# Routing each tile inside the pipeline instead of all tiles after it: a scratch region per expert and a table of slot tiles

## The diff under test

Each tile is now routed inside the pipeline, in stages that follow its second attention: `b` = i-6 gives the statistics, `r` = i-7 normalises, transposes and makes the logits, `d` = i-8 chooses the expert, ranks the tile's tokens and scatters them. The pipeline has two more iterations (LAG 8 for 6). Each expert owns a fixed region of `CAP` = 1664 rows in the scratch, so a slot is the expert's base, plus the running count over earlier tiles (`hsum`, summed by the same matmul that ranks), plus the rank. At the end the counts give, for each of the 20 slot tiles, an owner and an address; the read loop looks the address up. The scattered row shrinks to 196 numbers (raw row, probability, id, mean, reciprocal root), and the expert stage normalises rows after reading (`normalise`). Filling the scratch is split into 15 transfers during the first stage. `w2` is waited for only ahead of the first second-layer matmul, and the expert biases are loaded behind it.

```diff
-R_H, R_P, R_ID, ROW = D, 2 * D, 2 * D + 1, 2 * D + 2
+R_P, R_ID, R_M, R_S, ROW = D, D + 1, D + 2, D + 3, D + 4
+CAP = NT * TT // 128 * 128
...
-        LEAD, LAG = 4, 6
+        LEAD, LAG = 4, 8
...
             sp.wait_ge(S["hattn1"], NT)
-            sp.dma_start(eb2[:], bcast("e_b2", eb2)).then_inc(S["moe_in"], 16)
             for e in range(E):
-                sp.dma_start(w2[:, e, :, :], io["e_w2"][:, e, :, :]).then_inc(S["moe_in"], 16)
-
+                sp.dma_start(w2[:, e, :, :], io["e_w2"][:, e, :, :]).then_inc(S["w2_in"], 16)
+            sp.dma_start(eb2[:], bcast("e_b2", eb2)).then_inc(S["w2_in"], 16)
+
+            def load_slots(j, q):
+                row = nc.sync.value_load(address[0:1, bass.ds(j, 1)], min_val=0, max_val=E * CAP)
+                sp.dma_start(xg[q][:], xs[bass.ds(row, 128), :]).then_inc(xg_in[q], 16)
+
+            sp.wait_ge(S["address_ready"], 1)
             sp.wait_ge(S["scat_done"], 16 * NT)
...
+            def router_root(t):
+                pool.wait_ge(S["r_stat"], t + 1)
+                step(g.tensor_tensor(mrow[:, t, R_S:R_S + 1], mrow[:, t, R_S:R_S + 1], eps[:TT, 0:1], ALU.add))
+                g.tensor_tensor(mrow[:, t, R_S:R_S + 1], mrow[:, t, R_S:R_S + 1], mhalf[:TT, 0:1], ALU.pow).then_inc(S["r_root"], 1)
+
+            def scatter(t):
+                pool.wait_ge(S["r_root"], t + 1)
+                pool.wait_ge(S["slot_ready"], t + 1)
+                pool.wait_ge(S["prob_ready"], t + 1)
...
+                g.indirect_dma_start(out=xs, out_offset=bass.IndirectOffsetOnAxis(ap=slot[:, t:t + 1], axis=0),
+                                     in_=mrow[:, t, :], in_offset=None).then_inc(S["scat_done"], 16)
...
+                if has(b):
+                    router_root(b)
+                if has(d):
+                    scatter(d)
...
+            def rank(t):
+                after(pe, "hot_ready", t + 1)
+                after(pe, "hattn1", t + 2)
+                after(pe, "slot_ready", t)
+                after(pe, "qx_ready0", t + 11)
+                mm(rank_ps, tri[:, 0, :], hot[t % 2][:], start=True, stop=False)
+                mm(rank_ps, tri[:, 1, :], hsum[t % 2][:], start=False, stop=True).then_inc(S["rk_ready"], 1)
+
+            def turn_router(t):
+                after(pe, "rt_norm", t + 1)
+                after(pe, "oT_evac1", t + 1)
+                after(pe, "rt_evac", t)
+                for c in range(2):
+                    m = tr(rT_ps[:, c * TT:(c + 1) * TT], xr[t % 2][:, c * KC:(c + 1) * KC], ident[:TT, :TT])
+                m.then_inc(S["rt_tr"], 1)
+
+            def logits(t):
+                after(pe, "rt_evac", t + 1)
+                after(pe, "lg_evac", t)
+                for c in range(2):
+                    m = mm(lg_ps, mxT[t % 2][0:KC + c, c, :], wr[0:KC + c, c, :], start=(c == 0), stop=(c == 1))
+                m.then_inc(S["lg_ready"], 1)
...
                 if has(q):
                     turn_quant(q)
+                if has(d):
+                    rank(d)
                 if has(a + 3):
                     queries_keys0(a + 3)
...
                 if has(b + 3):
                     queries_keys1(b + 3)
+                if has(r):
+                    turn_router(r)
                 if has(b):
                     turn_heads(1, b)
...
                 if has(b):
                     project1(b)
+                if has(r):
+                    logits(r)
...
+            def choose(t):
+
+                u = t % 2
+                after(dve, "lg_evac", t + 1)
+                after(dve, "lex_ready", t - 1)
+                step(v.tensor_reduce(lmax[u][:], lgs[u][:], AX.X, ALU.max))
+                v.tensor_scalar(lsh[u][:], lgs[u][:], lmax[u][:, 0:1], None, ALU.subtract).then_inc(S["lsh_ready"], 1)
+                after(dve, "lsh_ready", t + 1)
+                step(v.scalar_tensor_tensor(cand[u][:], lsh[u][:], 0.0, rev[:], ALU.is_ge, ALU.mult))
+                step(v.tensor_reduce(cmax[u][:], cand[u][:], AX.X, ALU.max))
+                after(dve, "rk_ready", t)
+                step(v.tensor_tensor(hot[u][:], cand[u][:], view(cmax[u][:], [[0, E]]), ALU.is_equal))
+                v.tensor_tensor(hsum[1 - u][:], hsum[u][:], hot[u][:], ALU.add).then_inc(S["hot_ready"], 1)
+
+            def place(t):
+
+                u = t % 2
+                after(dve, "rk_ready", t + 1)
+                after(dve, "qk_ready0", t + 12)
+                step(v.tensor_tensor(slotw[u][:], rank_ps, hot[u][:], ALU.mult))
+                step(v.tensor_reduce(slotf[u][:], slotw[u][:], AX.X, ALU.add))
+                v.tensor_copy(slot[:, t:t + 1], slotf[u][:]).then_inc(S["slot_ready"], 1)
...
                 if has(b + 1) and has(a):
                     shifted(b + 1)
+                if has(d):
+                    choose(d)
                 if has(a + 3):
                     head_squares(a + 3)
+                if has(r):
+                    router_norm(r)
+                if has(d):
+                    place(d)
...
                 if has(b):
                     residual(1, b)
                     router_stats(b)
+                if has(d):
+                    probability(d)
...
+            def normalise(j, q):
+                dve.wait_ge(xg_in[q], 4 * (j - q) + 16)
...
+                v.tensor_scalar(xnr[q % 2][:], xg[q][:, 0:D], xg[q][:, R_M:R_M + 1], xg[q][:, R_S:R_S + 1],
+                                ALU.subtract, ALU.mult).then_inc(S["xn_ready"], 1)
```

More of the change, by code:

```diff
@@ L92, in build @@
         warm = sb("warm", [128, 1])
-        mmv = sb("mmv", [TT, NT, 2])
+        hsum0 = sb("hsum0", [TT, E])
+        ecap = sb("ecap", [TT, E])
         tick = sb("tick", [1, 1])
@@ L143, in build @@
         w1 = sb("w1", [KC + 1, E, 2, FF])
+        pair = lambda name, shape, dt=F32: [sb(f"{name}{u}", shape, dt) for u in range(2)]
+        mrow = sb("mrow", [TT, NT, ROW])
+        xr = pair("xr", [TT, D])
+        mxT = pair("mxT", [KC + 1, 2, TT])
+        lgs = pair("lgs", [TT, E])
+        lmax = pair("lmax", [TT, 1])
+        lsh = pair("lsh", [TT, E])
+        lex = pair("lex", [TT, E])
+        lsum = pair("lsum", [TT, 1])
+        cand = pair("cand", [TT, E])
+        cmax = pair("cmax", [TT, 1])
+        hot = pair("hot", [TT, E])
+        hsum1 = sb("hsum1", [TT, E])
+        hsum = [hsum0, hsum1]
+        slotw = pair("slotw", [TT, E])
+        slotf = pair("slotf", [TT, 1])
+        slot = sb("slot", [TT, NT], U32)
         blk = ExitStack()
@@ L194, in build @@
         m2 = lambda name, shape, dt=F32: [sb(f"{name}{u}", shape, dt) for u in range(2)]
[L195 to L207, removed]
         ntile = sb("ntile", [TT, E])
@@ L210, in build @@
         ends = sb("ends", [TT, E])
[L211 to L214, removed]
         past = sb("past", [1, NS + 2, E])
+        passed = sb("passed", [1, NS + 2, E])
         own = sb("own", [1, NS + 2])
+        first = sb("first", [1, NS + 2])
+        adr = sb("adr", [1, NS + 2])
+        own7 = sb("own7", [1, NS + 2])
+        address = sb("address", [1, NS + 2], I32)
         owner = sb("owner", [1, NS + 2], I32)
+        xnr = m2("xnr", [128, D])
         xg = [sb(f"xg{q}", [128, ROW]) for q in range(4)]
@@ L292, in build @@
         pT_ps = [bank[3], bank[4], bank[3]]
+        rT_ps = bank[3][:KC, 2 * TT:4 * TT]
+        lg_ps = bank[2][:TT, D + 2 * TT:D + 2 * TT + E]
+        rank_ps = bank[0][:TT, 2 * D:2 * D + E]
         sum_ps = bank[6][:2 * TAPS, 128:128 + TP]
@@ L389, in _ @@
             sp.dma_start(w1[KC:KC + 1], io["e_w1"][KC:KC + 1]).then_inc(S["moe_in"], 16)
-            for i in range(NT + LEAD):
+            for i in range(NT + 4):
                 if i % 2 == 0 and i // 2 < E:
@@ L470, in _ @@
                 g.memset(oT1[u][KC:KC + 1, :, :], 1.0).then_inc(S["ms_small"], 1)
-            pool.wait_ge(S["ms_small"], 6)
+            for u in range(2):
+                g.memset(mxT[u][KC:KC + 1, :, :], 1.0).then_inc(S["ms_small"], 1)
+            pool.wait_ge(S["ms_small"], 8)
             ln_root(0, 0)
@@ L481, in _ @@
             pool.wait_ge(S["vz_clear"], 6)
+            pool.wait_ge(S["wt_in"], 16 * NW)
+            step(g.tensor_copy(mrow[:, :, R_ID].bitcast(U32), tokid[:]))
             def head_root(t):
@@ L524, in _ @@
                     spread_keys(b + 3)
[L527 to L542, removed]
+                if has(b):
+                    router_root(b)
+                if has(d):
+                    scatter(d)
+                if b == NT - 1:
+                    pool.wait_ge(S["hattn1"], NT)
+                    pool.wait_ge(S["r_root"], NT)
+                    for u in range(2):
+                        g.memset(xgT[u][KC:KC + 1, :, :], 1.0).then_inc(S["ms_small"], 1)
             for j in range(NS):
@@ L667, in turn_tokens0 @@
                 after(pe, "v_evac1", t - 7)
+                after(pe, "lg_evac", t - 10)
                 for c in range(2):
@@ L682, in weighted0 @@
                     after(pe, "oT_evac1", t - 6)
```

(139 more changed lines are left out.)

80 lines of the change are left out of this document (28 added, 52 removed).

## The program it belongs to

```python
xt = x.reshape(-1, d)                       # x is layer-normalised h
logits = xt @ Ws + bs                       # 8 experts
probs = jax.nn.softmax(logits, axis=-1)
routes = jnp.argmax(probs, axis=-1)
prob_max = jnp.max(probs, axis=-1)
h = gelu(jnp.einsum('td,edf->etf', xt, W1) + b1[:, None, :])
y = jnp.einsum('etf,efd->etd', h, W2) + b2[:, None, :]
out = jnp.take_along_axis(y, routes[None, :, None], axis=0)[0] * prob_max[:, None]
...
h = h + _L1_ffn_ref(_layernorm(h), ...)
```

## Where the time went without the edit

| what | value |
|---|---|
| time, median of 3 | 952.18 us (943.86 to 953.21) |
| profiled execution: time, span | 943.24 us, 941.0 us |
| PE busy | 794.7 us (84%) |
| DVE busy | 603.9 us (64%) |
| ACT busy | 512.6 us (54%) |
| POOL busy | 252.6 us (27%) |

### Profiler output for the unedited kernel

One profiled execution on the slowest core, in us unless ns is written; L12 is line 12 of the kernel. 1 busy time (PEld: TensorE's weight loads), 2 busy tenths in 40 slices (PEclk: granted clock), 3 DMA queues, 4 the chain that ended last, 5 costly groups with the idle time before them and its releaser, 6 DMA issues.

```text
span 941.0 us, 16398 instructions
## 1 busy us (share of the span) xinstructions
PE 794.7 (84%) x5916; PEld 603.9 (64%) x5917; DVE 603.9 (64%) x1378; ACT 512.6 (54%) x948; POOL 252.6 (27%) x268
## 2 busy tenths in 40 slices
PE   4599989999999998778878999998978886049997
PEld 3456555665665555446666787787866776049997
DVE  6799999999999989355455646645564334313443
ACT  2566656687766664025657767767665442012321
POOL 1231111111111122114655444434221101422122
PEclk9999999999999999968888989989897785569999
DMA  8000300032000000001121121212221215222120
GB/s 231 19 18 18 78 18 18 18 144 77 18 18 18 3 1 1 16 3 26 26 48 26 45 65 26 52 23 48 49 45 23 45 24 235 62 81 62 56 60 14
DMA packets 38347, 43.67 MB, mean 46 GB/s; under 512 B 27562, under 2 KB 31239, under 8 KB 38066
## 3 DMA queue, kind: packets, MB, share of 16 engines
q1 hardware_dynamic: 36002, 38.61, 15.3%
q0 software_dynamic: 1984, 3.85, 1.4%
q10 hardware_dynamic: 288, 0.25, 0.1%
HBM read 32.49 MB, written 14.64 MB: 50 GB/s over the span
## 4 chain that ended last, share of the span: by engine, by line
PE 69%; DVE 10%; ACT 5%; issue 5%; POOL 3%; DMA 1%; POOLq 0%; SPq 0%; DVEq 0%; ACTq 0%
PE psum L599 16%; PE psum L964 6%; PE psum L610 6%; PE psum L840 5%; PE psum L975 4%; PE psum L684 4%; PE psum L727 3%; PE psum L575 3%; PE psum L829 3%; PE psum L564 2%; PE psum L852 2%; DVE wmapT L1301 2%; PE psum L818 2%; POOL slots_in L541 2%; PE psum L698 2%
## 5 line engine op out<-in xcount | busy, mean ns | idle before, releaser
L599 PE MATMUL psum<-wmapT,hpix 126*96 126x400 f32 x512 | 190.9, 513 | 1.3 <-DVE samp L1308 1.3
L1301 DVE TENSOR_TENSOR wmapT<-wmapT,tentx 126x800 f32<-126x800 f32 (+1 forms) x128 | 135.3, 1057 | 6.6
L1026 ACT ACTIVATE wmapT<-pall,pixneg 126x800 f32<-126x800 f32 (+1 forms) x128 | 119.2, 956 | 20.1 <-POOL pall L437 19.7
L599 PEld LDWEIGHTS psum<-wmapT,hpix 126*96 126x96 f32 x512 | 79.5, 164 | 72.8 <-issue 70.6
L437 POOL PARTITION_BROADCAST pall<-prowx x16 | 32.4, 2023 | 282.0 <-issue 245.2
L1292 DVE TENSOR_SCALAR wmapT<-wmapT 126x800 f32<-126x800 f32 (+1 forms) x128 | 82.9, 648 | 1.5 <-ACT wmapT L1026 0.6
L610 PE MATMUL psum<-wdcn,samp 128*104 128x192 f32 x384 | 67.6, 334 | 11.0 <-issue 10.6
L610 PEld LDWEIGHTS psum<-wdcn,samp 128*104 128x104 f32 x384 | 62.8, 173 | 14.9 <-issue 14.6
L1224 ACT ACTIVATE hT<-psum 128x768 f32<-128x768 f32 x20 | 16.2, 812 | 101.1 <-PE psum L964 101.1
L964 PE MATMUL psum<-xgT,w1s 96*128 96x128 f32 x480 | 57.5, 281 | 0.0
L964 PEld LDWEIGHTS psum<-xgT,w1s 96*128 96x128 f32 x480 | 57.0, 197 | 0.5 <-DVE xgT L1659 0.5
(11 more groups left out here) (229 smaller groups left out, 1607.8 us busy)
## 6 DMA issues: line engine op xcount, KB each, us to landing
w<-in_e_w SPq DMA_DIRECT2D x16, 576.0 KB
xcol<-in_xcol SPq DMA_DIRECT2D x32, 189.0 KB, 3.4
rel_scratch<-se SPq DMA_DIRECT2D x16, 375.4 KB
slots_in<-in_empty SPq DMA_DIRECT2D x1, 3860.0 KB
xg<-slots_in SPq DMA_DIRECT2D x20, 193.0 KB, 2.4
rel<-rel_scratch SPq DMA_DIRECT2D x64, 31.7 KB
wdcn<-in_dcn_w SPq DMA_DIRECT2D x1, 1152.0 KB
raw<-in_f_w SPq DMA_DIRECT2D x2, 576.0 KB, 8.6
```

The lines of the kernel that those rows point to most:

```text
L599: m = mm(samp_ps[b % 2][:C1, 0:TAPS * POS], hpix[t % 3][:, b, k, :], wmapT[t % 2][:, k, b, :, :], start=(k == 0), stop=(k == NK - 1))
L1026: nc.scalar.activation(wmapT[t % 2][:n, k, b, :, :], pall[t % 2][:n, 0, b, :, :], ACT.Abs, bias=pixneg[:n, 1 + k:2 + k]).then_inc(absy_rea ...
L1301: v.tensor_tensor(w, w, tentx[:n, b, :, :], ALU.mult).then_inc(map_ready, 1)
```

## On the chip

Run time went up by 6.4%.

The changed kernel takes 1010.25 us (median of 4 runs, 1008.9 to 1016.59) against 952.53 us before: 1.064 times as long, 95% interval 1.057 to 1.072. The profiled execution took 1008.9 us, its span is 1007.1 us. The profiled execution of the kernel before took 943.24 us, some 9 us less than its median, so the differences between these two traces are up to 9 us larger than those of the medians.

What follows compares the result with a forecast made beforehand. The prediction took a serial chain of waits to bound the stretch behind the pipeline, and TensorE the experts' rate. With 37 us gained and 34 paid, 3 off the profiled 943, it predicted 945 us, range 922 to 967.

Steps and rivals of the forecast that it cites:

- The experts should start some 20 us after the projection instead of 57.6, a gain of 37 us: Behind the pipeline: only the last tile's routing, scatter, landing and read stay between last projection and experts, gaining 37 us.
- the last scatter's landing: Behind the pipeline, ahead of the experts' read: the landing of the one scatter left there, put at 3.0 us.
- The expert stage keeps its rate: In the expert layers: their steady rate, set by TensorE, should stay as it was.
- A stall of 2.6 us: At the rank matmul, choosing beside first attention: TensorE waits for VectorE 2.6 us, or 3.3 with GpSimd's scatter first.
- About 4 us in each of eight iterations, 32 us: In the pipeline's eight iterations where choosing overlaps first attention: stall plus 1.0 us of new matmuls, 32 us in all.
- The drain, where TensorE waits anyway, adds 2 us: In the pipeline's last iterations, second attention alone: the routing adds only 2 us because TensorE already waits there.
- The rival: In the pipeline: stall lowers the clock, GpSimd's late roots delay VectorE, 6 us per iteration, 965 us; slower by over 1%: 0.31.
- The sum itself: Whole kernel: 37 us gained behind the pipeline, 34 paid in it, 3 us off the profiled 943.

## Afterwards

### Why the prediction was wrong

The forecast was 945 us, no change, with a range from 922 to 967; measured were 1010.25 us. The main cause is a wait that the forecast did not see. The change moves ScalarE's evacuation of the second attention's values, and puts the new one of the logits, behind a table load and an exponential of 3.2 us, and TensorE can't begin the next iteration until they are done. It stops for 2.6 to 2.8 us in six of the nine iterations of the middle, those in which the first attention still begins new tiles, and once ahead of them, and then works at the lower clock level: in a usual iteration the granted clock was 0.50 in the 16.6 us behind this stop. Made alone in the old kernel, this move of one 0.3 us evacuation took it from 952.3 to 994.7 us. The second cause is the one that was forecast, TensorE's wait for VectorE's choice of the expert ahead of the rank matmul. In the changed kernel, ScalarE's order put back alone gave 979.77 us, the expert chosen earlier on VectorE alone gave 986.93 us, and both together 949.96 us, with no work removed.

Step by step:

- "The experts should start some 20 us after the projection instead of 57.6, a gain of 37 us": right. 20.85 us against 57.5, a gain of 36.7 us. One term of it was not: the last scatter's landing, put at 3.0 us, took 6.49 beside the weights' loads, and the sum came out all the same.
- The expert stage keeps its rate: right, 105.3 us against 104.6.
- "A stall of 2.6 us" at the rank matmul, behind VectorE's choice of the expert: right as a mechanism. Measured were 17.3 us of waiting for eight tiles, 2.2 each. Choosing earlier removed all but 1.9 us of it and took 23 us off the time, and 30 us where ScalarE's order had been put back too; eight stalls of 2.6 us make 21 us.
- "About 4 us in each of eight iterations, 32 us": this is the step that failed. It counted one stall and the new matmuls, and the stop behind ScalarE stood at nothing. The nine iterations of the middle grew by 65.2 us, a usual one by 11.4 us. The forecast read TensorE's and VectorE's order in the diff, but not ScalarE's, and not the new condition of the first transposition. It also priced a stall at its own length. TensorE's idle time in the middle grew by only 21.9 us (39.5 against 17.6); its busy time grew by 43.3 us. An iteration's new matmuls cost 1.0 us at the full clock (18.4 us of matmuls against 17.4), some 9 us in all, so by this estimate about 34 us are the same work done at the lower clock. The kernel before with only the values' evacuation moved shows it without any new work: its middle grew by 36.8 us, 9.3 of them idle time of TensorE and 27.5 busy time for as many matmuls.
- "The drain, where TensorE waits anyway, adds 2 us": wrong, 27.0 us. In these iterations the rank was the first or nearly the first thing TensorE did, and it waited 10.9 us in six for a choice that itself needs the previous iteration's last results; the granted clock there fell from 0.80 to 0.65. With the rank moved behind the transpositions of the probabilities the drain fell from 103.9 to 83.4 us.
- The rival, "the stall also lowers the granted clock", 6 us per iteration and 965 us, named the right effect, and put it at about half of what a usual iteration lost (11.4 us). It had it follow from VectorE's stall and from GpSimd's late roots; the stop that cost most was the one behind ScalarE.
- The sum itself: 3 us off the traced 943 gives 940 us, and off the median of 952 gives 949; the forecast of 945 lies between. The rival's 965 comes out from the median (952 less 37, and 48 and 2 added).

On the clock the Trainium skill, "TensorE: Matmul & The Clock Gate", section "Part 1: The HAM clock gate", says that the throttled state is the default and that activity releases it, at levels of 1.2 and 2.4 GHz. The traces agree: a stop of 2.75 us was followed by a granted clock of 0.50, the 1.2 GHz level, and an iteration of the kernel before in which TensorE was busy 17.4 of 19.2 us shows 1.00.

What stays open: with ScalarE's order put back, the choice made earlier and the rank of the drain moved, the kernel takes 947.5 us, a ratio of 1.002 (0.995 to 1.008) to the kernel before, although its tail is 37 us shorter. Against the trace of the kernel before, its start is 4.7 us longer, the middle 28.7 and the drain 7.4. The drain's part is new matmuls (7.0 us of busy time at the same clock). In the middle about 9 us are new matmuls and 3.5 us more idle time; a stop of about 1.0 us at the start of five iterations is left, 4.7 us in all, in which the next iteration waits for the logits' evacuation. The rest, about 16 us, is the same work at the lower clock (0.86 against 0.94), for a reason that no run here isolates.

### What to carry to other kernels

When work is put into a full pipeline, read the order of every engine, also of one that is half idle: what counts is whether the engine that sets the pace now waits for something queued behind a long operation. Price a stop of TensorE by the matmuls that follow it at the lower clock, not by its length; here the second price was the larger. And if a small evacuation shares a PSUM bank with the next iteration's first matmul, put it ahead of the long activation; another bank for it may do as well, which was not tried here.

### What the runs showed of the hardware that was not expected

- A stop of 2.6 to 2.8 us at the start of an iteration was followed by the lower clock each time in the iterations looked at: for 12.9 and 16.6 us in two of the changed kernel, and for 13.4 us in one of the kernel before with the values evacuated late. With that move alone the stops, 2.6 us each in six iterations of the middle and one ahead of it, cost 42 us. A stop of 1.5 us, further on in each iteration of the kernel before, was followed by it in some iterations and not in others: with the same instructions the iterations took 19.2 or 22.3 to 22.4 us, and in the long ones the granted clock was 0.51 for 6.3 us, beginning some 2 us after the stop.
- One and the same kernel can differ by over 13 us between executions, with the clock: the kernel before took 939.9 us at a mean granted clock of 0.914 and 953.4 us at 0.895 on the same chip.
- The last scatter's landing took 5.5 to 6.5 us in the five traces in which the second expert weights and the biases (eight loads of 576 KB and one of 768 KB) were being loaded beside it, and 3.0 us in the two with no such load running, although its row was half as long in the five (196 numbers against 386).
